# Two scratch halves instead of one for the GELU of a gated feed-forward stage, in a kernel whose list order follows from its buffers

## The chip, the cores and the metric

The kernel runs on all 8 cores of one Trainium2 chip, one launch, each core on its own share of the rows. The metric is the device time in microseconds (us) of the slowest core. Of the five engines of a core, PE (TensorE) multiplies matrices, ACT (ScalarE) evaluates functions such as GELU, DVE (VectorE) does elementwise work, POOL (GpSimd) and SP (SyncE) here mostly issue DMA transfers. Each engine works through its own list of instructions in order.

## The reference, cut to what matters

Two layers of attention and feed-forward. The change lies in the feed-forward half of the first layer's windowed block, which runs twice (DEPTH = 2):

```
h = shift_token(x)
h = (h - mu) / sqrt(var + 1e-05) * lg + lb
h = h @ w1 + b1                      # 1024 -> 2 x 2730
a, g = split(h, 2)
h = a * gelu(g)
x = x + h @ w2 + b2                  # 2730 -> 1024
```

## The kernel before

**Stages.** The kernel is a row of stages, each closed by a barrier over all engines. The feed-forward stage, `emit_l0ffn_ffn`, is one function called twice, once for 25 tiles of 128 tokens and once for 17. It takes the tiles in blocks of four: 6 full blocks and a block of one tile in the first call, 4 full blocks and a block of one tile in the second, 12 blocks in all.

**One block.** The block's tokens are loaded, normalised, and transposed into `hTf` (8 pieces of 128 features by up to 512 tokens; the trace calls its memory `xhT`). Then comes the first product, in 22 chunks `cc` of 128 hidden features (the last has 42). For each chunk two weight pieces of 256 KB are loaded by SP from DRAM: the value weights into `w1a_buf` (the trace calls it `wqk_buf`, L1036) and the gate weights into `w1g_buf` (L1040), both from `w1_st` (`w_st` in the trace). Each buffer has two halves, chosen by `cc % 2`. Eight matmuls sum the value part into a half of `PS_MM` (L1050) and eight the gate part into a half of `PS_S` (L1056), again chosen by `cc % 2`. ACT then writes GELU of the gate part to `junk` (L1062), and DVE multiplies the value part with it into `pT_g` (L1067; the trace calls it `PTA`). After the 22 chunks a second product (L1085) runs over `pT_g` with weights loaded in 128 KB pieces into `w2_buf`, in two halves of the output.

**What sets the order.** The order on the engines is not the order of the code. Class `K` notes for each operation which keys (names of buffers or their halves) it reads and writes, and derives whom it must wait for: a reader waits for the last writer, a writer for the last writer and for all readers since. `finalize` gives each operation a level, one more than the highest level of those it waits for, and sorts every engine's list by level, by code order within a level (L121). So a key that is shared or split changes not only waits but also the place of every later operation in the lists of PE and SP. With the waits shown, a list names the semaphores: `c_sync_w1a0` is the landing of value weights in half 0, `c_sync_w1g1` that of gate weights in half 1, `tns`, `scl`, `vec` are counts of finished operations of PE, ACT and DVE.

**The chunks go in pairs.** As both halves are free at a block's start, chunks 0 and 1 have equal levels, and from there an even chunk E and the odd chunk O after it advance nearly in step through the whole block: 11 pairs, 10 changes from one pair to the next. Below, gE0 to gE7 are the eight gate matmuls of the even chunk of a pair, aE0 to aE7 its value matmuls, gO and aO those of the odd chunk; GE, AE, GO, AO are the four weight loads. A load of the next pair waits for the last matmul (7) that reads the same half in this pair. Where the lag of O behind E comes from: before the change `junk` is one key, so the GELU of O waits for DVE's product of E, and every later level of O is two higher than that of E.

Of the kernel before, what the change touches and what calls it, by code (L numbers as in the profile page):

```python
# [10 lines left out]
AF = mybir.ActivationFunctionType  # L11
# [154 lines left out]
def build_nc(n_stages=N_STAGES, dbg=None):  # L166
    nc = bass.Bass("TRN2", target_bir_lowering=False)
    k = K()
# [55 lines left out]
    with contextlib.ExitStack() as ctx:  # L224
# [5 lines left out]
        def ps(name, shape, dt):  # L230
# [29 lines left out]
        junk = sb("junk", [TIL, D], F32)  # L260
        cst = sb("cst", [TIL, 4], F32)
        junk2s = sb("junk2s", [TIL, D], F32) if spy_out is not None else None
        ynorm = sb("ynorm", [TIL, D], F32)
# [12 lines left out]
        b1a_col = sb("b1a_col", [TIL, 22], F32)  # L276
# [45 lines left out]
                      writes=["cst"])  # L322
        k.op("vector", lambda e: e.memset(hT_ring[:, 0, :], 0.0),
             writes=[("hT", 0)])
        k.op("vector", lambda e: e.memset(hT_ring[:, 1, :], 0.0),
             writes=[("hT", 1)])
# [100 lines left out]
        for bi, tiles in enumerate(blocks):  # L427
# [10 lines left out]
            for ii, j in enumerate(tiles):  # L438
# [3 lines left out]
                    reads=[("XW", j % XWN), "statm", "stati"], writes=[("a", ii)])  # L442
# [9 lines left out]
            for ni in range(16 if _ph >= 2 else 0):  # L452
# [4 lines left out]
                      writes=[("wqk", wring)])  # L457
                psr = ni % 4
                for d in range(8):
# [4 lines left out]
                        reads=[("wqk", wring), ("xhT", ring)],  # L464
                        writes=[PSQ1K[psr]])
# [4 lines left out]
                    reads=["SMBq", "SMBf"], writes=[PSQ1K[psr]])  # L470
                if ni < 8:
# [4 lines left out]
                        reads=[PSQ1K[psr], "cst"], writes=["qT"])  # L476
                else:
# [3 lines left out]
                        reads=[PSQ1K[psr]], writes=["kT"])  # L481

            for ii, j in enumerate(tiles if _ph >= 3 else []):
                for nh in range(2):
                    psr = (ii * 2 + nh) % 4
                    for d in range(8):
# [6 lines left out]
                            reads=[("xhT", ring), "wv"], writes=[PSQ1K[psr]])  # L493
# [4 lines left out]
                        reads=["SMBq", "SMBf"], writes=[PSQ1K[psr]])  # L498
                    if (ii * 2 + nh) % 2 == 0:
# [3 lines left out]
                            reads=[PSQ1K[psr]], writes=["v"])  # L503
                    else:
# [4 lines left out]
                            reads=[PSQ1K[psr]], writes=["v"])  # L509
# [8 lines left out]
            for ii, j in enumerate(tiles if _ph >= 5 else []):  # L518
                for g in range(4):
                    psr = g % 2  # L520
                    for hh in range(4):
# [8 lines left out]
                            reads=["kT", "qT"], writes=[("PSS", psr)])  # L530
# [5 lines left out]
                        reads=[("PSS", psr), "causalT"], writes=["sT"])  # L536
                    for hh in range(4):
# [8 lines left out]
                            reads=["sT", "v", "stsb"], writes=[("PSO", bank)])  # L546
# [6 lines left out]
                            reads=["qT", "stsb"], writes=[("PSO", bank)])  # L553

                for h in range(16):
# [6 lines left out]
                        reads=["ktok", "v"], writes=["PSST"])  # L562
                k.op("vector", lambda e: e.tensor_tensor(
                    state_acc[:], state_acc[:], PS_ST[:], op=ALU.add),
                    reads=["PSST", "stacc"], writes=["stacc"])
                k.op("vector", lambda e: e.tensor_copy(state_sb[:], state_acc[:]),
                    reads=["stacc"], writes=["stsb"])
# [65 lines left out]
                if _ph < 84:  # L633
# [6 lines left out]
                    writes=["stati"])  # L640
# [336 lines left out]
        def emit_l0ffn_ffn(l, y_done, out_stream, q_lo):  # L977
# [7 lines left out]
            for tiles in chunks4(q_lo, NT):  # L985
# [47 lines left out]
                for cc in range(22):  # L1033
                    wdt = 42 if cc == 21 else TIL
                    wr = cc % 2
                    k.dma("sync", "w1a%d" % wr, w1a_buf[:, wr, :, 0:wdt],  # L1036
                          w1_st[l, :, cc * TIL:cc * TIL + wdt]
                          .rearrange("(a p) b -> p a b", p=TIL),
                          writes=[("wqk", wr)])
                    k.dma("sync", "w1g%d" % wr, w1g_buf[:, wr, :, 0:wdt],  # L1040
                          w1_st[l, :, 2730 + cc * TIL:2730 + cc * TIL + wdt]
                          .rearrange("(a p) b -> p a b", p=TIL),
                          writes=[("w1g", wr)])
                    pa = PS_MM[:, 0, :] if cc % 2 == 0 else PS_MM[:, 1, :]
                    pak = ("PSMM", 0) if cc % 2 == 0 else ("PSMM", 1)
                    pg = PS_S[:, 0:512] if cc % 2 == 0 else PS_S[:, 512:1024]
                    pgk = ("PSS", 0) if cc % 2 == 0 else ("PSS", 1)
                    for d in range(8):
                        k.op("tensor", lambda e, d=d, cc=cc, wr=wr, wdt=wdt,
                             bcol=bcol, pa=pa: e.matmul(  # L1050
                            pa[0:wdt, 0:bcol],
                            w1a_buf[:, wr, d, 0:wdt], hTf[:, d, 0:bcol],
                            start=(d == 0), stop=(d == 7)),
                            reads=[("wqk", wr), "hTf"], writes=[pak])
                        k.op("tensor", lambda e, d=d, cc=cc, wr=wr, wdt=wdt,
                             bcol=bcol, pg=pg: e.matmul(  # L1056
                            pg[0:wdt, 0:bcol], w1g_buf[:, wr, d, 0:wdt],
                            hTf[:, d, 0:bcol], start=(d == 0), stop=(d == 7)),
                            reads=[("w1g", wr), "hTf"],
                            writes=[pgk])  # L1060
                    k.op("scalar", lambda e, cc=cc, wdt=wdt, bcol=bcol, pg=pg:
                         e.activation(  # L1062
                        junk[0:wdt, 0:bcol], pg[0:wdt, 0:bcol], AF.Gelu,
                        bias=b1g_col[0:wdt, cc:cc + 1], scale=1.0),
                        reads=[pgk, "b1g"], writes=["junk"])
                    k.op("vector", lambda e, cc=cc, wdt=wdt, bcol=bcol, pa=pa:
                         e.scalar_tensor_tensor(  # L1067
                        pT_g[0:wdt, cc, 0:bcol], pa[0:wdt, 0:bcol],
                        b1a_col[0:wdt, cc:cc + 1], junk[0:wdt, 0:bcol],
                        op0=ALU.add, op1=ALU.mult),  # L1070
                        reads=[pak, "b1a", "junk"], writes=PT_KEYS)
                PSB = [PS_MM[:, 0, :], PS_MM[:, 1, :],
                       PS_S[:, 0:512], PS_S[:, 512:1024]]
                PSK = [("PSMM", 0), ("PSMM", 1), ("PSS", 0), ("PSS", 1)]
# [659 lines left out]
```

How the kernel before makes its waits and increments, by code:

```python
    def finalize(self):  # L108
# [30 lines left out]
        for e in ENGINES:  # L139
            water = {}
            for i in order[e]:
                o = self.ops[i]
                for d in sorted(o["deps"], key=lambda d: semval[d]):
                    s, v = semname[d], semval[d]
                    if water.get(s, 0) >= v:
                        continue
                    water[s] = v
                    queues[e].append(
                        lambda en, s=s, v=v: en.wait_ge(self.semh[s], v))
                inc = 16 if o["ch"] is not None else 1
                queues[e].append(
                    lambda en, o=o, s=semname[i], inc=inc:
                    o["fn"](en).then_inc(self.semh[s], inc))
        return queues, sems, semname, semval
# [1420 lines left out]
            @block.sync  # L1575
            def _(sync):
                for fn in queues["sync"]:
                    fn(sync)
                for s, v in fin:
                    sync.wait_ge(k.semh[s], v)
```

## Time and profile before

| | |
|---|---|
| median of 3 runs | 11083.28 us (11079.08 to 11094.19) |
| the profiled execution | 11142.6 us, its span 11141.1 us on core 0 |
| PE busy | 5493.4 us, 49% of the span |
| ACT busy, DVE busy | 1576.7 us (14%), 3157.0 us (28%) |
| DMA | 584.17 MB moved, mean 52 GB/s |
| full blocks of the stage, first product | from about 4340 to 6095 us and 7870 to 8930 us of the span, with other work between |

The profiled execution is the slowest core of one run with the profiler on; a time of the trace is a place in that execution. An engine's idle time is put down to what released it; where several releases were needed, to the last. The granted clock of PE is given as a share of full speed: 1.00 is 2.4 GHz, 0.50 is 1.2 GHz, a value between is a mix over the stretch. Matmul records can be missing here and there.

### The profile page before, as it was taken

The numbers are of one execution on the slowest core, as the hardware profiler recorded it, in microseconds if no ns is written. First come the engines' busy times: TensorE is split into PE (matmuls) and PEld (weight loads), VectorE is DVE, ScalarE is ACT, GpSimd is POOL, SyncE is SP. The second block draws the span as 40 slices with busy tenths as digits, with TensorE's granted clock in tenths as the row PEclk, the third lists the DMA queues.
The fourth block names the chain that finished last, engine by engine and source line by source line (L and its number), as shares of the span: only waits on it lengthen the run. The fifth ranks groups of instructions, "written<-read, shape, count | busy, mean of one in ns | idle before, by whom it ended". The sixth has DMA issues, their size and how long they took to land.

```text
span 11141.1 us, 104847 instructions; the slowest of 8 cores (11024.9 to 11141.1 us)
## 1 busy us (share of the span) xinstructions
PE 5493.4 (49%) x21766; PEld 2188.1 (20%) x22064; DVE 3157.0 (28%) x6070; ACT 1576.7 (14%) x3276; POOL 410.4 (4%) x627
## 2 busy tenths in 40 slices
PE   5554566634555554444665425554544442555533
PEld 2211222211222221111221112221211120122211
DVE  2111222215445452111011034444111102344323
ACT  1000000101222221000000002221000001233222
POOL 1111100010000000000000000000000000000000
PEclk7666666656555556777776555555777765655556
DMA  4444422130000002222322310000233235211121
GB/s 74 78 84 83 88 35 35 31 55 23 18 20 19 16 8 62 72 71 73 81 65 68 90 37 19 18 20 27 65 75 77 73 85 138 30 26 27 23 54 57
DMA packets 989949, 584.17 MB, mean 52 GB/s; under 512 B 808530, under 2 KB 915922, under 8 KB 989136
## 3 DMA queue, kind: packets, MB, share of 16 engines
q1 hardware_dynamic: 699696, 399.94, 13.5%
q0 software_dynamic: 289696, 177.51, 10.4%
q8 instruction: 264, 4.33, 0.2%
q14 instruction: 293, 2.40, 0.1%
HBM read 547.17 MB, written 128.97 MB: 61 GB/s over the span
## 4 chain that ended last, share of the span: by engine, by line
PE 37%; DMA 30%; issue 12%; DVE 12%; ACT 8%; SPq 1%; DVEq 0%; ACTq 0%; POOL 0%; POOLq 0%; PEldq 0%
DMA A2W<-XW 6%; DMA w_buf<-w_st 5%; PE PS_S L1056 4%; PE PS_MM L1050 4%; DMA wqk_buf<-w_l0a_qkvT 3%; DMA wqk_buf<-w_st 3%; DMA w1g_buf<-w_st 3%; DMA w1g_buf<-w_ffn_w 2%; PE PS_T L406 2%; ACT PTA L770 2%; DVE PTA L764 2%; PE PS_MM L1168 2%; PE PS_T L780 2%; PE PS_O L788 2%; PE PS_MM L1085 2%
## 5 line engine op out<-in xcount | busy, mean ns | idle before, releaser
L1056 PE MATMUL PS_S<-xhT,w1g_buf 128*128 128x512 bf16 (+2 forms) x2100 | 859.2, 416 | 296.5 <-DMA w1g_buf<-w_st 273.9
L1050 PE MATMUL PS_MM<-xhT,wqk_buf 128*128 128x512 bf16 (+3 forms) x2054 | 823.9, 410 | 153.9 <-DMA wqk_buf<-w_st 127.8
L1067 DVE SCALAR_TENSOR_TENSOR PTA<-PS_MM,b1a_col,junk 128x512 bf16<-128x512 f32 (+2 forms) x264 | 180.5, 684 | 1395.2 <-PE PS_MM L1050 1070.7
L1020 PE MATMUL PS_T<-identb_s,o_tok 128*128 128x128 bf16 x336 | 88.7, 264 | 982.4 <-DVE o_tok L1016 874.1
L780 PE MATMUL PS_T<-identb_s,PTA 128*128 128x128 bf16 x1680 | 465.3, 277 | 160.4 <-ACT PTA L770 97.8
L1085 PE MATMUL PS_MM<-w_buf,PTA 128*128 128x512 bf16 (+1 forms) x946 | 340.1, 433 | 392.9 <-DMA w_buf<-w_st 358.2
L788 PE MATMUL PS_O<-v_blk,EXT 128*128 128x64 bf16 x1680 | 366.9, 218 | 301.6 <-DVE EXT L784 261.3
L770 ACT ACTIVATE PTA<-PTA,stat 128x640 bf16<-128x640 f32 x336 | 277.9, 827 | 1155.5 <-PE PS_T L780 858.1
L406 PE MATMUL PS_T<-identb_s,a_tile 128*128 128x128 bf16 x488 | 129.0, 264 | 563.9 <-DVE a_tile L955 241.8
L461 PE MATMUL PS_S<-xhT,wqk_buf 128*128 128x512 bf16 (+1 forms) x567 | 212.6, 502 | 368.1 <-DMA wqk_buf<-w_l0a_qkvT 365.9
L406 PE MATMUL PS_T<-identb_s,o_tok 128*128 128x128 bf16 x528 | 143.1, 271 | 484.2 <-ACT o_tok L1149 248.0
L1062 ACT ACTIVATE junk<-PS_S,b1g_col 128x512 f32<-128x512 f32 (+2 forms) x264 | 167.2, 633 | 1283.4 <-PE PS_S L1056 1188.7
L1050 PEld LDWEIGHTS PS_MM<-xhT,wqk_buf 128*128 128x128 bf16 (+1 forms) x2112 | 222.2, 105 | 581.0 <-issue 505.8
L1056 PEld LDWEIGHTS PS_S<-xhT,w1g_buf 128*128 128x128 bf16 (+1 forms) x2112 | 223.5, 106 | 555.2 <-issue 458.6
L1168 PE MATMUL PS_MM<-xhT,wqk_buf 128*128 128x512 bf16 (+1 forms) x628 | 228.9, 480 | 209.5 <-DMA wqk_buf<-w_l_k 105.3
L375 ACT ACTIVATE junk<-A2W 128x1024 f32<-128x1024 f32 x59 | 62.3, 1057 | 1750.0 <-DMA A2W<-XW 1589.5
L1085 PE MATMUL PS_S<-w_buf,PTA 128*128 128x512 bf16 (+1 forms) x860 | 293.5, 422 | 3.5 <-DVE A2W L1098 0.8
L379 DVE TENSOR_REDUCE stat<-A2W 128x1 f32<-128x1024 f32 x59 | 72.0, 1220 | 779.9 <-DMA A2W<-XW 719.4
L1098 DVE SCALAR_TENSOR_TENSOR A2W<-PS_MM,fpart_s,XW 128x512 f32<-128x512 f32 x44 | 31.3, 747 | 920.9 <-PE PS_MM L1092 920.9
L461 PE MATMUL PS_MM<-xhT,wqk_buf 128*128 128x512 bf16 (+1 forms) x561 | 208.6, 517 | 168.1 <-DMA wqk_buf<-w_l0a_qkvT 151.9
L767 DVE TENSOR_REDUCE stat<-PTA 128x1 f32<-128x640 f32 x336 | 275.5, 820 | 34.2
L788 PEld LDWEIGHTS PS_O<-v_blk,EXT 128*128 128x128 bf16 x1680 | 174.7, 104 | 543.0 <-issue 499.2
(264 smaller groups left out, 8759.7 us busy)
## 6 DMA issues: line engine op xcount, KB each, us to landing
wqk_buf<-w_st SPq DMA_DIRECT2D x252, 256.0 KB, 3.8
w1g_buf<-w_st SPq DMA_DIRECT2D x252, 256.0 KB, 3.7
w_buf<-w_st SPq DMA_DIRECT2D x504, 128.0 KB, 2.1
wqk_buf<-w_l0a_qkvT POOLq DMA_DIRECT2D x144, 256.0 KB, 5.0
XW<-x_d SPq DMA_DIRECT2D x67, 512.0 KB, 3.5
x_d<-XW POOLq DMA_DIRECT2D x66, 512.0 KB, 2.9
w1g_buf<-w_ffn_w POOLq DMA_DIRECT2D x96, 227.5 KB, 4.6
w_st<-w1g_buf SPq DMA_DIRECT2D x96, 227.5 KB, 2.5
```

The costliest lines, as they stand in the source:

```text
L406: k.op("tensor", lambda e, c=c: e.transpose(PS_T[:, c * TIL:(c + 1) * TIL], src_ap_fn(c), identb[:]), reads=list(src_reads) + ["identb"], ...
L461: bcols=bcols, ring=ring: e.matmul(PSQ1[psr][:, 0:bcols], wqk_buf[:, wring, d, :], xhT[:, ring, d, 0:bcols], start=(d == 0), stop=False),
L764: k.op("vector", lambda e, mk=mk, sl_=sl_: e.tensor_tensor(Sm[:], sl_[:, 0:640], mk, op=ALU.add), reads=skeys[h % 2] + [mkk], writes=["Sm"])
L767: k.op("vector", lambda e: e.reduce_max(stat2[:, 40:41], Sm[:], axis=AX.X, negate=True), reads=["Sm"], writes=["stat2"])
L770: k.op("scalar", lambda e: e.activation(Pm[:], Sm[:], AF.Exp, bias=stat2[:, 40:41], scale=1.0, accum_out=stat[:, 40:41]), reads=["Sm", "st ...
L780: k.op("tensor", lambda e, c=c: e.transpose(PS_T[:, c * TIL:(c + 1) * TIL], Pm[:, c * TIL:(c + 1) * TIL], identb[:]), reads=["Pm", "identb ...
L788: k.op("tensor", lambda e, t5=t5, jt=jt, h=h, j=j: e.matmul(PS_O[:, j % 2, h * 64:(h + 1) * 64], PT5[:, t5, :], v_roll[:, jt % 8, h * 64:( ...
L1050: bcol=bcol, pa=pa: e.matmul(pa[0:wdt, 0:bcol], w1a_buf[:, wr, d, 0:wdt], hTf[:, d, 0:bcol], start=(d == 0), stop=(d == 7)),
L1056: bcol=bcol, pg=pg: e.matmul(pg[0:wdt, 0:bcol], w1g_buf[:, wr, d, 0:wdt], hTf[:, d, 0:bcol], start=(d == 0), stop=(d == 7)),
L1067: e.scalar_tensor_tensor(pT_g[0:wdt, cc, 0:bcol], pa[0:wdt, 0:bcol], b1a_col[0:wdt, cc:cc + 1], junk[0:wdt, 0:bcol], op0=ALU.add, op1=ALU. ...
L1085: ti=ti: e.matmul(PSB[ti], pT_g[0:wdt, cc, ti * TIL:(ti + 1) * TIL], w2_buf[0:wdt, wr, :], start=(cc == 0), stop=False),
L1168: bcols=bcols, ring=ring: e.matmul(PS_MM[:, psr, 0:bcols], wqk_buf[:, wring, d, :], xhT[:, ring, d, 0:bcols], start=(d == 0), stop=(d == 7)),
```

## The change

The GELU result gets two places instead of one. They are the two halves of `ynorm`, a 128 x 1024 float32 buffer that this stage does not use otherwise, chosen by `cc % 2`, with a key each. The arithmetic, the sizes, the number of instructions and of loads stay as they are.

```
+ gp = cc % 2
+ gsc = ynorm[0:wdt, gp * 512:gp * 512 + bcol]
  k.op("scalar", ... e.activation(
-     junk[0:wdt, 0:bcol], pg[0:wdt, 0:bcol], AF.Gelu,
+     gsc, pg[0:wdt, 0:bcol], AF.Gelu,
      bias=b1g_col[0:wdt, cc:cc + 1], scale=1.0),
-     reads=[pgk, "b1g"], writes=["junk"])
+     reads=[pgk, "b1g"], writes=[("gsc", gp)])
  k.op("vector", ... e.scalar_tensor_tensor(
      pT_g[0:wdt, cc, 0:bcol], pa[0:wdt, 0:bcol],
-     b1a_col[0:wdt, cc:cc + 1], junk[0:wdt, 0:bcol],
+     b1a_col[0:wdt, cc:cc + 1], gsc,
      op0=ALU.add, op1=ALU.mult),
-     reads=[pak, "b1a", "junk"], writes=PT_KEYS)
+     reads=[pak, "b1a", ("gsc", gp)], writes=PT_KEYS)
```

The lists of ACT, DVE and POOL keep their order; in those of PE and SP places change in this stage and nowhere else. Two places follow, both from the first block.

PE before, at the change from the second pair to the third (L1050 are value matmuls, L1056 gate matmuls; the row that waits for `c_sync_w1g0` is gE0, `w1a0` aE0, `w1g1` gO0, `w1a1` aO0; the row behind gE0 is aO7 of the pair before):

```order
L1050 MATMUL PS_MM<-xhT,wqk_buf 128x512 [waits tns]
L1056 MATMUL PS_S<-xhT,w1g_buf 128x512 [waits tns]
L1056 MATMUL PS_S<-xhT,w1g_buf 128x512 [waits c_sync_w1g0,scl]
L1050 MATMUL PS_MM<-xhT,wqk_buf 128x512 [waits tns]
L1050 MATMUL PS_MM<-xhT,wqk_buf 128x512 [waits c_sync_w1a0,vec]
L1056 MATMUL PS_S<-xhT,w1g_buf 128x512 [waits tns]
L1050 MATMUL PS_MM<-xhT,wqk_buf 128x512 [waits tns]
L1056 MATMUL PS_S<-xhT,w1g_buf 128x512 [waits tns]
L1056 MATMUL PS_S<-xhT,w1g_buf 128x512 [waits c_sync_w1g1,scl]
L1050 MATMUL PS_MM<-xhT,wqk_buf 128x512 [waits tns]
L1056 MATMUL PS_S<-xhT,w1g_buf 128x512 [waits tns]
L1050 MATMUL PS_MM<-xhT,wqk_buf 128x512 [waits c_sync_w1a1,vec]
```

PE now, at the same place (`x3` stands for three like rows, the last of them aO7):

```order
L1050 MATMUL PS_MM<-xhT,wqk_buf 128x512 [waits tns] x3
L1056 MATMUL PS_S<-xhT,w1g_buf 128x512 [waits c_sync_w1g0,scl]
L1056 MATMUL PS_S<-xhT,w1g_buf 128x512 [waits c_sync_w1g1,scl]
L1050 MATMUL PS_MM<-xhT,wqk_buf 128x512 [waits c_sync_w1a0,vec]
L1056 MATMUL PS_S<-xhT,w1g_buf 128x512 [waits tns] x2
L1050 MATMUL PS_MM<-xhT,wqk_buf 128x512 [waits tns]
L1056 MATMUL PS_S<-xhT,w1g_buf 128x512 [waits tns]
L1050 MATMUL PS_MM<-xhT,wqk_buf 128x512 [waits c_sync_w1a1,vec]
```

The last value matmul of the odd chunk, aO7, stood behind gE0 of the next pair and now stands ahead of it; gO0 stood behind six matmuls that need only the E loads or the old pair, and now follows gE0 at once. From aO0 to gE7 of the same pair the list holds 16 matmuls before and 20 now; the pair has 32 either way.

SP before, the four loads at the same change and the first of the next:

```order
L96 DMA w1g_buf<-w_st 128x8x128 [waits c_sync_w1g0,tns]
L96 DMA wqk_buf<-w_st 128x8x128 [waits c_sync_w1a0,tns]
L96 DMA w1g_buf<-w_st 128x8x128 [waits c_sync_w1g1,tns]
L96 DMA wqk_buf<-w_st 128x8x128 [waits c_sync_w1a1,tns]
L96 DMA w1g_buf<-w_st 128x8x128 [waits c_sync_w1g0,tns]
```

SP now:

```order
L96 DMA w1g_buf<-w_st 128x8x128 [waits c_sync_w1g0,tns]
L96 DMA w1g_buf<-w_st 128x8x128 [waits c_sync_w1g1,tns]
L96 DMA wqk_buf<-w_st 128x8x128 [waits c_sync_w1a0,tns]
L96 DMA wqk_buf<-w_st 128x8x128 [waits c_sync_w1a1,tns]
L96 DMA w1g_buf<-w_st 128x8x128 [waits c_sync_w1g0,tns]
```

The order GE, AE, GO, AO became GE, GO, AE, AO; the `tns` count that AO waits for is that of aO7.

## Rows read from the trace of the kernel before

**Rows 1.** The page's span and its chain that ended last, by engine.
```profile
span 11141.1 us, 104847 instructions; the slowest of 8 cores (11024.9 to 11141.1 us)
...
PE 37%; DMA 30%; issue 12%; DVE 12%; ACT 8%; SPq 1%; DVEq 0%; ACTq 0%; POOL 0%; POOLq 0%; PEldq 0%
```
**Rows 2.** The page's costliest groups: the gate matmuls, idle time before them.
```profile
L1056 PE MATMUL PS_S<-xhT,w1g_buf 128*128 128x512 bf16 (+2 forms) x2100 | 859.2, 416 | 296.5 <-DMA w1g_buf<-w_st 273.9
```
**Rows 3.** Line L1062, the GELU: what ended ACT's idle time (us, times).
```profile
  DVE PTA L1067: 75.0, 67
```
**Rows 4.** SP's loads in one pair: start us, us, engine, line, operation.
```profile
4698.55 0.36 SPq L96 DMA_DIRECT2D w1g_buf<-w_st  x1
...
4702.83 0.36 SPq L96 DMA_DIRECT2D wqk_buf<-w_st  x1
4709.52 0.36 SPq L96 DMA_DIRECT2D w1g_buf<-w_st  x1
```
**Rows 5.** PE in that pair, in order of time.
```profile
4702.15 0.38 PE L1056 MATMUL PS_S<-xhT,w1g_buf 128*128 128x512 bf16 x1 [2.08 <-DMA w1g_buf<-w_st]
4702.37 0.38 PE L1050 MATMUL PS_MM<-xhT,wqk_buf 128*128 128x512 bf16 x1
...
4705.83 0.38 PE L1050 MATMUL PS_MM<-xhT,wqk_buf 128*128 128x512 bf16 x1 [0.69 <-DMA wqk_buf<-w_st]
4706.04 0.38 PE L1056 MATMUL PS_S<-xhT,w1g_buf 128*128 128x512 bf16 x1
```
**Rows 6.** Windows: from:to, length, engines' busy us (count), PEclk, DMA share, GB/s.
```profile
4698.55:4709.52 10.97, 7.54 (x33) 3.09 (x33) 1.50 (x2) 1.37 (x2) 0.00 (x0) 1.00 0.48 96
```
**Rows 7.** Windows of eight pairs each, one in every full block; their sum.
```profile
5968.57:6076.46 107.89, 81.62 (x252) 28.75 (x256) 12.01 (x16) 10.99 (x16) 0.00 (x0) 0.71 0.40 78
...
8511.00:8599.42 88.42, 64.50 (x253) 25.56 (x257) 12.01 (x16) 10.99 (x16) 0.00 (x0) 0.94 0.49 96
...
sum 976.92, PE 719.96 PEld 268.51 DVE 120.11 ACT 109.92 POOL 0.00; mean PE 72.00 PEld 26.85 DVE 12.01 ACT 10.99 POOL 0.00
```
**Rows 8.** Windows of the ten full blocks' first change of pair; their sum.
```profile
5634.49:5647.54 13.05, 9.07 (x27) 3.10 (x27) 1.50 (x2) 2.66 (x3) 0.00 (x0) 0.65 0.44 81
...
8187.65:8201.84 14.19, 9.11 (x28) 3.29 (x28) 1.50 (x2) 2.66 (x3) 0.00 (x0) 0.76 0.41 74
8498.98:8511.00 12.02, 7.72 (x28) 2.86 (x28) 1.50 (x2) 2.66 (x3) 0.00 (x0) 0.86 0.45 88
...
sum 128.68, PE 83.83 PEld 30.08 DVE 15.02 ACT 26.57 POOL 0.00; mean PE 8.38 PEld 3.01 DVE 1.50 ACT 2.66 POOL 0.00
```
**Rows 9.** SP and PE at two such first changes, in order of time.
```profile
4661.39 0.38 SPq L96 DMA_DIRECT2D wqk_buf<-w_st  x1
...
4667.65 1.10 PE L1056 MATMUL PS_S<-xhT,w1g_buf 128*128 128x512 bf16 x2
...
5303.88 0.38 SPq L96 DMA_DIRECT2D wqk_buf<-w_st  x1
...
5305.91 1.34 SPq L96 DMA_DIRECT2D w1g_buf<-w_st  x1
...
5308.85 0.42 PE L1056 MATMUL PS_S<-xhT,w1g_buf 128*128 128x512 bf16 x1 [4.27 <-DMA w1g_buf<-w_st]
...
5311.08 0.58 PE L1056 MATMUL PS_S<-xhT,w1g_buf 128*128 128x512 bf16 x1 [0.22 <-DMA w1g_buf<-w_st]
```
**Rows 10.** Windows of a one-tile block: its first change, then eight pairs.
```profile
6217.52:6228.26 10.74, 4.12 (x29) 2.82 (x28) 0.70 (x2) 2.03 (x4) 0.00 (x0) 0.65 0.49 98
6228.26:6310.94 82.68, 40.23 (x258) 26.70 (x257) 5.61 (x16) 5.86 (x16) 0.00 (x0) 0.50 0.52 102
```
**Rows 11.** The end of a first product and the start of the second.
```profile
4785.41 0.69 ACT L1062 ACTIVATE junk<-PS_S,b1g_col 128x512 f32<-128x512 f32 x1 [9.63 <-PE PS_S L1056]
...
4787.33 0.68 ACT L1062 ACTIVATE junk<-PS_S,b1g_col 42x512 f32<-42x512 f32 x1 [1.24 <-PE PS_S L1056]
...
4789.36 0.38 PE L1085 MATMUL PS_MM<-w_buf,PTA 128*128 128x512 bf16 x1 [1.81 <-DVE PTA L1067]
```

More of the change, by code:

```diff
@@ L1060, in emit_l0ffn_ffn @@
                             writes=[pgk])
-                    k.op("scalar", lambda e, cc=cc, wdt=wdt, bcol=bcol, pg=pg:
-                         e.activation(
-                        junk[0:wdt, 0:bcol], pg[0:wdt, 0:bcol], AF.Gelu,
+                    gp = cc % 2
+                    gsc = ynorm[0:wdt, gp * 512:gp * 512 + bcol]
+                    k.op("scalar", lambda e, cc=cc, wdt=wdt, bcol=bcol, pg=pg,
+                         gsc=gsc: e.activation(
+                        gsc, pg[0:wdt, 0:bcol], AF.Gelu,
                         bias=b1g_col[0:wdt, cc:cc + 1], scale=1.0),
-                        reads=[pgk, "b1g"], writes=["junk"])
-                    k.op("vector", lambda e, cc=cc, wdt=wdt, bcol=bcol, pa=pa:
-                         e.scalar_tensor_tensor(
+                        reads=[pgk, "b1g"], writes=[("gsc", gp)])
+                    k.op("vector", lambda e, cc=cc, wdt=wdt, bcol=bcol, pa=pa,
+                         gsc=gsc: e.scalar_tensor_tensor(
                         pT_g[0:wdt, cc, 0:bcol], pa[0:wdt, 0:bcol],
-                        b1a_col[0:wdt, cc:cc + 1], junk[0:wdt, 0:bcol],
+                        b1a_col[0:wdt, cc:cc + 1], gsc,
                         op0=ALU.add, op1=ALU.mult),
-                        reads=[pak, "b1a", "junk"], writes=PT_KEYS)
+                        reads=[pak, "b1a", ("gsc", gp)], writes=PT_KEYS)
                 PSB = [PS_MM[:, 0, :], PS_MM[:, 1, :],
```

## The prediction

> **What bounds the kernel now.** I read the page first: span, chain by engine [rows 1]. No engine is busy half the time; the chain is 37% PE and 30% DMA, so the question for this stage is what its matmuls wait for. The costliest groups answer it: the gate matmuls had 296.5 us of idle PE ahead of them, 273.9 of it ended by the landing of their weights [rows 2]. Then the view of line L1062, whose wait the change names: ACT was held back by DVE's product of the chunk before, 67 times and 75.0 us in all [rows 3]. That wait costs little: PE asks for the GELU's result only at the next use of the bank, a weight load later. So the wait removed is not the matter; the new places on PE and SP are.
>
> The timeline of one pair shows the loop they sit in [rows 4, 5]; the window of that pair has the granted clock at 1.00, its upper level [rows 6]. GE is issued at 4698.55 when gE7 has ended. PE runs the 7 matmuls that are left ahead of gE0 and stops; gE0 starts at 4702.15, 3.60 us after the issue. aO7 stands behind it, starts at 4702.37, and only its end lets SP issue AO, at 4702.83: 0.68 us. aO0 starts at 4705.83, 3.00 us later, having waited for that landing. From there 16 matmuls, one every 0.21 us (4705.83 to 4706.04), run to gE7, and the next GE goes out at 4709.52: 3.69 us. Sum 3.60 + 0.68 + 3.00 + 3.69 = 10.97 us, the window's length [rows 6]. So a pair is two loads in series and a run of matmuls, and PE idles in two pieces. Over ten full blocks the eight pairs measured in each take 976.92 / 80 = 12.21 us each [rows 7]; from the fastest block to the slowest the granted clock falls from 0.94 to 0.71 and the time goes from 88.42 to 107.89 us.
>
> **The change part by part.**
>
> *The GELU's wait* goes. While it lasts PE waits for weights in any case, so inside a block it is worth nothing. The exception is a block's end: the second product waits for DVE's last product, which waits for the last GELU, which waits for PE [rows 11]. gO7 comes two places after gE7 instead of seven, so the second GELU (start 4787.33) can follow the first at once (4785.41 + 0.69 = 4786.1), DVE's two products then follow each other, and the second product starts about 1.0 us sooner after gE7. 12 blocks: -12 us. GELU and product themselves are as long as before; their data only lie elsewhere.
>
> *The two serial loads become four loads in a burst.* gO7, aE7 and aO7 now all stand within five places behind gE7, ahead of PE's stop, so GE, GO, AE, AO go out one after the other and AO no longer waits for gE0. Only one place of the trace before has such a burst: the first change of pair in each block, where the chunks have not yet drawn apart. There the four issues take 5305.91 - 5303.88 = 2.03 us, the second load's matmul starts 4.97 us after the first issue and the fourth's 7.20 us after it, with 0.22 us of waiting for just that landing [rows 9]. In another block the fourth's matmul, the second of two that took 1.10 us from 4667.65, starts at about 4668.1, 6.7 us after the first issue [rows 9]. In the pair above aO0 started 7.28 us after the GE issue (4705.83 - 4698.55). So the four land hardly sooner than the two in series did. I take the fourth at 6.7 to 7.2 us.
>
> *The run after the last wait grows.* From aO0 to gE7 there are 20 matmuls instead of 16. At the upper clock that is 19 x 0.215 + 0.46 (the last one's length and the issue) = 4.55 us. A pair at clock 1.00: 6.7 to 7.2 + 4.55 = 11.25 to 11.75 us, against 10.97: +0.3 to +0.8.
>
> *The clock.* PE is nearly idle from about 1.1 us after the first issue to the third landing, with two single matmuls between, where now two stops of about 2 and 0.7 us have nine matmuls between them. The first changes show what that does: their ten windows have 128.68 / 10 = 12.87 us, at clocks of 0.65 to 0.86, where the steady pairs had 0.71 in the slowest block and 0.94 in the fastest, and this though 26 matmuls fall in them and not 32 [rows 8]. After the fourth landing 19 matmuls follow in those windows, 20 will in the new pair: one more at 0.215 / 0.76 = 0.28 us, 13.15 us. A part of that low clock belongs to the block's start, behind transposes at half clock, so I take 13.0 us: 0.8 more than 12.21. The ends are +0.3 (no more half-clock time than now) and 14.19 - 12.21 = +2.0 (the worst window of rows 8 in every pair). Below zero is the first rival.
>
> The Trainium skill, page "TensorE: Matmul & The Clock Gate", section "HAM oscillation — how this bites in real kernels", says that a matmul loop which stops for each weight transfer drops to the lower clock at every stop and starts each burst slow. By it every new pair would begin its 25 matmuls at 1.2 GHz, which is rival B below with its 11288 us; the clocks of rows 8 agree in part.
>
> *Sum.* Nine steady changes in each of ten full blocks: 90 x 0.8 = +72. The first change of each block: gO0 now precedes six matmuls of E that ran ahead of its landing, so 26 matmuls instead of 19 come after it; 7 x 0.28 = 2.0, ten times: +20 (bounds 7 x 0.215 = 1.5 and 7 x 0.43 = 3.0). The two one-tile blocks: the burst's window is 10.74 us and a steady pair 82.68 / 8 = 10.34 [rows 10], so about 0.3 each for 18 pairs and 1 for each first change: +7. Block ends: -12. Total 72 + 20 + 7 - 12 = +87 us. The profiled execution would go from 11142.6 to 11230; its clock and its DMA are those of one run, 59 us above the median of the runs shown, so I put the difference on the median: 11083 + 87 = 11170 us. With the ends: 27 + 15 + 7 - 12 = +37 (11120) and 180 + 30 + 7 - 12 = +205 (11288).
>
> Every core runs the same list and waits for no other, so the slowest core's time moves as one core's does.
>
> **Rivals.**
>
> *A. One wait instead of two: faster.* AO no longer stands behind GE's landing. If the four loads do not slow each other, each is there 3.0 us after its issue as AO was, AO goes out at +2.0, aO0 starts at 5.0, and a pair takes 5.0 + 4.55 = 9.55 us at full clock, 1.4 less: 90 x -1.4 - 12 = -138, 10945 us. It decides at a fourth landing of 10.97 - 4.55 = 6.4 us with an equal clock. For it: AO's 3.00 us when nothing else was in flight [rows 4, 5]. Against it: 6.7 and 7.20 us where the burst exists [rows 9], and a DMA share of 0.48 over the whole pair [rows 6], which would have to fit in half of it.
>
> The Trainium skill, page "DMA: Bandwidth & Descriptors", section "Rules for kernel authors", advises issuing transfers early and waiting late, as their fixed cost then overlaps. By that the burst would pay the fixed cost once where the two loads in series pay it twice, as in A; rows 9 do not bear it out.
>
> *B. The clock stays low: much slower.* PE's near idleness brings the clock to 0.5 at every change and it takes a good part of the run to come back. Price: +2.0 per pair as in the worst first change, +205 in all, 11288 us. For it: six of the ten first changes have a clock of 0.74 or less, down to 0.65. Against it: the other four have 0.76 to 0.86, and the mean of all is 12.87 us [rows 8].
>
> *C. An even trade: no change.* Landing and clock come out as now, the longer run after the last wait is paid by the shorter wait ahead of it, and only the block ends show: -12, 11071 us. That is also what comes if the new places mean nothing and the change is only the wait it names. For it: 6.7 + 4.55 is within 0.3 of 10.97. Against it: the first changes take 0.66 us more with six matmuls fewer.
>
> **How the numbers follow.** Forecast (two waits replaced by a burst that lands no sooner, at a lower clock; 11110 to 11220) 0.66, A 0.10, B 0.12, C 0.12. The predicted time is the forecast's. Within 0.2% (22 us, about what a measurement of this kernel tells from no change) lies C; faster is A; the forecast and B are slower: 0.10, 0.12, 0.78. The range goes from 11070, which takes C in and leaves A out, to 11255, in the lower half of B; about 0.17 stays outside.
>
> **What would show it.** In the changed trace: SP's issues in the order GE, GO, AE, AO within about 2 us; gE0 at some 3.6 us, gO0 at 4.5 to 5, aE0 at 5.5 to 6 after the first issue, each ended by its own landing; eight pairs of a full block at 100 to 108 us with a clock of 0.70 to 0.85. ACT's wait for DVE at L1062 near nothing, and the second product about 3 us after gE7. A pair under 11.5 us on average, or a fourth landing before 6.0 us, would prove the forecast wrong.

## The result, and the profile after

The kernel after takes 11271.45 us (median of 8 runs, 11244.85 to 11324.03), the kernel before 11090.7 us beside it (8 runs). The ratio is 1.0162, 95% interval 1.0142 to 1.0182: about 181 us slower, where the prediction had 87. The profiled execution of after took 11265.28 us; its slowest core is core 7. First the page: span, chain by engine, and the gate matmuls with the idle time ahead of them.

```profile
span 11263.7 us, 105187 instructions; the slowest of 8 cores (11202.8 to 11263.7 us)
...
PE 38%; DMA 29%; DVE 12%; issue 12%; ACT 7%; SPq 2%; DVEq 0%; ACTq 0%; POOL 0%; POOLq 0%; PEldq 0%
...
L1056 PE MATMUL PS_S<-xhT,w1g_buf 128*128 128x512 bf16 (+1 forms) x2112 | 909.1, 442 | 387.5 <-DMA w1g_buf<-w_st 387.4
```

Against [rows 1, 2] the shares hardly move. The waits for the gate weights rose from 273.9 to 387.4 us, and the gate matmuls themselves became longer, 416 to 442 ns in the mean. The wait that the change names is gone: ACT idles for PE alone ahead of the GELU, and not for DVE as in [rows 3].

```profile
  PE PS_S L1056: 1767.4, 131
  PE PS_MM L1050: 13.6, 1
```

The timeline of one steady pair of core 7 answers to [rows 4, 5]; the last row of SP is the next GE.

```profile
4742.87 0.98 SPq L96 DMA_DIRECT2D w1g_buf<-w_st  x2
...
4744.01 1.66 SPq L96 DMA_DIRECT2D wqk_buf<-w_st  x2
4746.30 0.55 PE L1056 MATMUL PS_S<-xhT,w1g_buf 128*128 128x512 bf16 x1 [2.12 <-DMA w1g_buf<-w_st]
4747.50 0.58 PE L1056 MATMUL PS_S<-xhT,w1g_buf 128*128 128x512 bf16 x1 [0.66 <-DMA w1g_buf<-w_st]
4748.71 0.59 PE L1050 MATMUL PS_MM<-xhT,wqk_buf 128*128 128x512 bf16 x1 [0.63 <-DMA wqk_buf<-w_st]
...
4750.37 0.63 PE L1056 MATMUL PS_S<-xhT,w1g_buf 128*128 128x512 bf16 x1
4750.80 0.63 PE L1050 MATMUL PS_MM<-xhT,wqk_buf 128*128 128x512 bf16 x1
...
4753.28 0.38 PE L1050 MATMUL PS_MM<-xhT,wqk_buf 128*128 128x512 bf16 x1
4753.50 0.38 PE L1056 MATMUL PS_S<-xhT,w1g_buf 128*128 128x512 bf16 x1
...
4756.55 0.36 SPq L96 DMA_DIRECT2D w1g_buf<-w_st  x1
```

SP issues GE, GO, AE, AO within 2.8 us. gE0, gO0 and aE0 start 3.43, 4.63 and 5.84 us after the first issue, each ended by its own landing. aO0 starts at 4750.80, 7.93 us after it, **and waits for nothing**: PE gets there late because from aE0 on the matmuls start 0.43 us apart (4750.37 to 4750.80), the lower clock level. Eleven of the 25 matmuls from aE0 to gE7 run so; from 4753.28 they start 0.22 us apart. Their durations say the same: 0.63 us, then 0.38.

Windows of core 7: the eight pairs of that block, then the sum over ten blocks, then the sum of the ten first changes; they answer to [rows 7] and [rows 8].

```profile
4703.08:4811.30 108.22, 77.59 (x258) 28.63 (x257) 12.01 (x16) 10.13 (x16) 0.00 (x0) 0.79 0.42 78
...
sum 1088.93, PE 789.56 PEld 289.07 DVE 120.09 ACT 101.68 POOL 0.00; mean PE 78.96 PEld 28.91 DVE 12.01 ACT 10.17 POOL 0.00
...
sum 147.10, PE 88.87 PEld 34.01 DVE 15.01 ACT 25.50 POOL 0.00; mean PE 8.89 PEld 3.40 DVE 1.50 ACT 2.55 POOL 0.00
```

A steady pair takes 1088.93 / 80 = 13.61 us. On the eight cores it is 13.61 to 13.71, mean 13.68 (each from its ten windows of eight pairs). Before, [rows 7] gave 12.21 us, but those are core 0's: cores 0 and 1 had 12.21 and 12.30, the other six 11.65 to 11.78, mean of all 11.86. So a pair costs 1.82 us more on the mean core and 1.48 on core 0. First changes went from 12.78 to 14.85 us (means over all cores), and the one-tile blocks lost 0.9 us at their first change and under 0.1 a pair.

What sets cores 0 and 1 of before apart is a granted clock that is neither of the two levels. In four of their ten windows the trace grants them 0.81 for 68 to 83% of the time and 1.00 at no time. One pair of core 0 has 0.81 throughout, and its matmuls start 0.26 us apart, between the 0.22 and the 0.43 of the two levels:

```profile
5343.31:5354.84 11.53, 8.88 (x32) 3.28 (x32) 1.50 (x2) 1.37 (x2) 0.00 (x0) 0.81 0.44 92
...
5350.64 0.44 PE L1056 MATMUL PS_S<-xhT,w1g_buf 128*128 128x512 bf16 x1
5350.91 0.44 PE L1050 MATMUL PS_MM<-xhT,wqk_buf 128*128 128x512 bf16 x1
```

So a clock between 0.50 and 1.00 need not be a mix of these two: the 0.71 of [rows 7] is 0.50 for 31% and 0.81 for 68% of its window. Over the ten windows cores 0 and 1 had 0.81 for a third of the time, the other six cores for 0 to 9% of it.

The block end on core 0 answers to [rows 11].

```profile
4806.47 1.26 ACT L1064 ACTIVATE ynorm<-PS_S,b1g_col 128x512 f32<-128x512 f32 x2 [13.14 <-PE PS_S L1056]
...
4809.42 0.38 PE L1087 MATMUL PS_MM<-w_buf,PTA 128*128 128x512 bf16 x1 [1.34 <-DVE PTA L1069]
```

The two GELUs follow each other, and the second product starts 2.95 us after the first of them (before 4789.36 - 4785.41 = 3.95): the forecast gain of 1.0 us. Over the full blocks of all cores the mean goes from 3.86 to 2.79 us. Summed on the mean core: 90 x 1.82 + 10 x 2.07 + 3 - 12 x 1.0 = 175 us; the spans of the two profiled executions differ by 174 us in the mean of the eight cores (11068.6 to 11242.6).

### The profile page after: what moved, and what is told of

It is laid out like the page before. It is cut to its first block, busy times and chain, and to the rows that moved or that the text cites. A ratio compares the mean times of both kernels' runs of the same rounds, so it can differ in the third digit from the quotient of the medians.

```text
span 11263.7 us, 105187 instructions; the slowest of 8 cores (11202.8 to 11263.7 us)
## 1 busy us (share of the span) xinstructions
PE 5628.4 (50%) x22064; PEld 2211.4 (20%) x22064; DVE 3154.5 (28%) x6070; ACT 1564.8 (14%) x3276; POOL 411.1 (4%) x627
## 4 chain that ended last, share of the span: by engine, by line
PE 38%; DMA 29%; DVE 12%; issue 12%; ACT 7%; SPq 2%; DVEq 0%; ACTq 0%; POOL 0%; POOLq 0%; PEldq 0%
DMA A2W<-XW 6%; DMA w_buf<-w_st 5%; PE PS_MM L1050 4%; DMA wqk_buf<-w_st 4%; PE PS_S L1056 4%; DMA wqk_buf<-w_l0a_qkvT 3%; DMA w1g_buf<-w_ffn_w 2%; PE PS_T L406 2%; ACT PTA L770 2%; DVE PTA L764 2%; PE PS_MM L1170 2%; PE PS_T L780 2%; PE PS_MM L1087 2%; PE PS_O L788 2%; PE PS_S L461 2%
## 5 line engine op out<-in xcount | busy, mean ns | idle before, releaser
L1056 PE MATMUL PS_S<-xhT,w1g_buf 128*128 128x512 bf16 (+1 forms) x2112 | 909.1, 442 | 387.5 <-DMA w1g_buf<-w_st 387.4
L1050 PE MATMUL PS_MM<-xhT,wqk_buf 128*128 128x512 bf16 (+3 forms) x2112 | 866.8, 420 | 117.6 <-DMA wqk_buf<-w_st 84.0
L1069 DVE SCALAR_TENSOR_TENSOR PTA<-PS_MM,b1a_col,ynorm 128x512 bf16<-128x512 f32 (+2 forms) x264 | 180.5, 684 | 1525.9 <-PE PS_MM L1050 1354.3
L1087 PE MATMUL PS_MM<-w_buf,PTA 128*128 128x512 bf16 x968 | 343.6, 430 | 395.3 <-DMA w_buf<-w_st 372.2
L1056 PEld LDWEIGHTS PS_S<-xhT,w1g_buf 128*128 128x128 bf16 x2112 | 236.5, 112 | 710.8 <-issue 604.3
L1064 ACT ACTIVATE ynorm<-PS_S,b1g_col 128x512 f32<-128x512 f32 (+2 forms) x264 | 153.6, 631 | 1421.4 <-PE PS_S L1056 1407.5
L1050 PEld LDWEIGHTS PS_MM<-xhT,wqk_buf 128*128 128x128 bf16 (+1 forms) x2112 | 231.7, 110 | 540.6 <-issue 431.2
L877 PE MATMUL PS_MM<-wv_res,EXT 128*128 128x512 bf16 x448 | 170.3, 436 | 222.4 <-DMA woT_res<-w_ffn_wo 197.6
```

The costliest lines, as they stand in the source:

```text
L1050: bcol=bcol, pa=pa: e.matmul(pa[0:wdt, 0:bcol], w1a_buf[:, wr, d, 0:wdt], hTf[:, d, 0:bcol], start=(d == 0), stop=(d == 7)),
L1056: bcol=bcol, pg=pg: e.matmul(pg[0:wdt, 0:bcol], w1g_buf[:, wr, d, 0:wdt], hTf[:, d, 0:bcol], start=(d == 0), stop=(d == 7)),
L1069: gsc=gsc: e.scalar_tensor_tensor(pT_g[0:wdt, cc, 0:bcol], pa[0:wdt, 0:bcol], b1a_col[0:wdt, cc:cc + 1], gsc, op0=ALU.add, op1=ALU.mult),
L1087: ti=ti: e.matmul(PSB[ti], pT_g[0:wdt, cc, ti * TIL:(ti + 1) * TIL], w2_buf[0:wdt, wr, :], start=(cc == 0), stop=False),
```

## Experiments

Two theories at the start. *Order:* the new places on PE and SP cost the time, through the clock above all. *Wait:* the buffers or the removed wait cost it. Later ones ask which landing counts, and whether four loads can be hidden at all.

**1. The named part alone, and the order alone.** In the first kernel the GELU has its two buffers and doesn't wait, and the old dependency counts only when the levels are worked out:

```diff
-                for d in o["deps"]:
+                for d in o["deps"] | o.get("lvl", set()):
...
-                        reads=[pgk, "b1g"], writes=[("gsc", gp)])
+                        reads=[pgk, "b1g"], writes=[("gsc", gp)],
+                        lvl=[t_stt])
```

> The change's named part alone: the GELU writes two halves of ynorm in turn and no longer waits for DVE's product, but PE's and SP's lists are word for word those of the kernel before. Theory (the order of PE and SP is the cause): the wait and the place of the data are worth nothing, and since gO7 is seven places behind gE7 as before, not even the block ends gain; 11080 to 11100 us, ratio to before 0.998 to 1.002; eight pairs on the slowest core as before, about 97.7 us. Rival (the two buffers or the wait itself, not the order, cost the time): about 11270 us, ratio 1.016.

Measured: 11129.87 us against 11123.87, ratio 1.0001 (0.9991 to 1.0011).

The second has it the other way round, one `junk`, with a wait that doesn't count for the level:

```diff
-                for d in sorted(o["deps"], key=lambda d: semval[d]):
+                for d in sorted(o["deps"] | o.get("soft", set()), ...):
...
-                    gsc = ynorm[0:wdt, gp * 512:gp * 512 + bcol]
+                    gsc = junk[0:wdt, 0:bcol]
...
+                        soft=[t_stt])
```

> The other half: PE's and SP's lists are those of the kernel after, but the GELU writes the one junk buffer and waits for DVE's product of the chunk before, as in the kernel before. Theory (order): as after, 11265 to 11290 us, ratio to before 1.016 to 1.018 (up to 12 us above after, where the wait costs a piece of the block ends); eight pairs 108 to 110 us. Rival (buffers or wait): 11090 us, ratio 1.00.

Measured: 11285.02 us, ratio 1.0139 (1.0121 to 1.0158). The time is where the theory put it; the ratio is lower than after's because before itself took 11124 us in these runs. The sums of the ten eight-pair windows on the slowest core show the two kinds of pair, first the named part alone (12.12 us each), then the order alone (13.77 us):

```profile
sum 969.46, PE 710.98 PEld 264.09 DVE 120.07 ACT 109.96 POOL 0.00; mean PE 71.10 PEld 26.41 DVE 12.01 ACT 11.00 POOL 0.00
```

```profile
sum 1101.84, PE 799.27 PEld 291.23 DVE 120.10 ACT 110.21 POOL 0.00; mean PE 79.93 PEld 29.12 DVE 12.01 ACT 11.02 POOL 0.00
```

So in the old order the wait and the buffers are worth nothing, and the new order alone brings the whole loss. Only the gain at the block ends needs both: with the order alone the second product starts 3.64 to 3.82 us after the first GELU (means of the cores), in after 2.74 to 2.91, so 0.9 us of the 1.0 is the removed wait's. What PE's list and SP's list each contribute was not taken apart.

**2. Work for PE during the burst.**

```diff
+                def warm(n, after):
+                    for _ in range(n if nt_b == 4 else 0):
+                        k.op("tensor", lambda e: e.matmul(
+                            PS_ST[:], identb[:], hTf[:, 0, :], ...),
+                            reads=["hTf", "identb"], waits=[after])
...
+                    if cc >= 2 and cc % 2 == 0:
+                        warm(9, tk[("a", cc - 1, 6)])
```

(and 4 each ahead of gO0 and aE0)

> The kernel after with extra matmuls on PE in the ten full blocks: at each change of pair 9 ahead of gE0, 4 between gE0 and gO0, 4 between gO0 and aE0, all of data that is there, into a PSUM bank whose content nobody reads, so that PE has work while the loads are under way. The loads, their order and their issue times stay. Theory (most of the loss is the clock: PE stands near idle during the burst, and the run that follows begins at the lower level): the run from aE0 goes at the upper level, a steady pair takes 11.2 to 11.7 us and not 13.6, eight pairs 90 to 94 us, and the whole 11040 to 11110 us, ratio to before 0.996 to 1.002. Rival 1 (the loads land later than before and the longer run costs, the clock is little of it): pairs 13.2 to 13.8, 11250 to 11300 us. Rival 2 (the extra work itself delays what waits behind it): over 11300 us.

Measured: 11130.45 us, ratio 1.0001 (0.9990 to 1.0011): the whole loss is gone, though the loads and their order are those of after and PE has 17 matmuls more per pair. One pair, then the sum over 80, on core 0:

```profile
4683.84:4695.38 11.54, 10.93 (x50) 4.60 (x50) 1.50 (x2) 1.27 (x2) 0.00 (x0) 1.00 0.51 92
...
sum 950.55, PE 887.35 PEld 365.22 DVE 120.12 ACT 101.57 POOL 0.00; mean PE 88.74 PEld 36.52 DVE 12.01 ACT 10.16 POOL 0.00
```

The granted clock is 1.00 and a pair takes 11.88 us, 0.2 above the range expected (11.77 to 11.99 on the eight cores, mean 11.86). The loads did not land sooner: on the six cores whose records are complete aE0 starts 6.09 to 6.32 us after the first issue, in after 5.96 to 6.20. What differs is the run behind it: aO0 1.1 us after aE0 where after needs 2.05, and of the 24 steps from aE0 to gE7 hardly one is over 0.3 us (0.02 to 0.11 a pair) where after has 9.2 to 10.0. From aE0 to gE7 that is 5.2 us instead of 7.0 to 7.2; less the 0.1 by which aE0 starts later here, it is the 1.8 us a pair that after loses to the lower clock level. The total is 20 us above what was expected: up to 0.3 us in each of 90 pairs, and first changes of 12.9 to 14.3 us (means of the cores), where the 17 matmuls stand ahead of the first wait.

**3. The pair of before at the upper clock.** The same filling, 9, 3 and 3 matmuls, in the kernel before (diff as above, other places).

> The kernel before, its order kept, with extra matmuls on PE in the ten full blocks as in the filled version of after: 9 ahead of gE0, 3 ahead of aE0, 3 ahead of aO0 at each change of pair, into a PSUM bank nobody reads. It gives the pair of before at the upper clock, to stand beside 11.88 us, the mean pair that the filled version of after measured on core 0. Theory (the change costs two things: a little in the burst and the longer run, and more in the clock): the pair of before goes from 12.0 to 10.9 to 11.3 us, 90 x about -0.9, so 11030 to 11070 us where before has 11124, ratio 0.991 to 0.996; then about 0.8 of the change's 1.8 us per pair is landing and run, and 1.0 is clock. Rival (all of the change's loss is clock): the pair comes to 11.8 to 12.0 us, ratio 0.998 to 1.002, as before loses nothing to its clock.

Measured: 11095.28 us, ratio 0.9994 (0.9973 to 1.0014): the total missed. The trace shows why it can't decide. Sums over 80 pairs and a window of each, on core 4 and on core 3 of the same execution:

```profile
4650.56:4738.97 88.41, 85.75 (x371) 35.85 (x377) 12.01 (x16) 10.99 (x16) 0.00 (x0) 1.00 0.49 96
...
sum 900.50, PE 856.73 PEld 358.75 DVE 120.14 ACT 109.92 POOL 0.00; mean PE 85.67 PEld 35.87 DVE 12.01 ACT 10.99 POOL 0.00
...
5305.29:5406.42 101.13, 100.59 (x377) 39.09 (x376) 12.02 (x16) 11.00 (x16) 0.00 (x0) 0.81 0.42 84
...
sum 982.81, PE 968.46 PEld 383.68 DVE 120.10 ACT 109.95 POOL 0.00; mean PE 96.85 PEld 38.37 DVE 12.01 ACT 10.99 POOL 0.00
```

From the third block on cores 0 to 3 were granted 0.81 to 0.93, on core 3 with PE busy 100.59 of 101.13 us; no run here shows why, and the slowest core sets the time. Cores 4 to 7 had 1.00 in all ten blocks and took 11.26, 11.32, 11.49 and 11.52 us a pair, mean 11.39. So the theory's pair is nearly met (10.9 to 11.3) and the rival's is not. On the same cores 4 to 7 a pair of before takes 11.72 us, one of after 13.67 and one of the filled after 11.88. At the upper clock, then, the order of after costs 0.5 us more (landing and the longer run). Clock is the rest: before lost 11.72 - 11.39 = 0.3 us a pair to it and after loses 13.67 - 11.88 = 1.8. Of the 1.95 us that the change costs a pair on these cores, 1.5 are clock. These traces were not taken side by side, and the pair of before varied between executions (mean of all cores 11.86 in the first, 12.0 with the named part alone). The runs bear the 0.3 out: in four of the ten, every core had a mean clock of 0.655 or more, and these took 11069 to 11078 us where before beside them took 11103; 90 x 0.33 is 30 us. The 54 to 94 us expected were too much.

Why the low level costs before so little is in its own trace. There too the matmuls from aE0 on start at the lower level, in 38 to 45 of 80 pairs on each of six cores (in after in 76 to 80). A pair of core 7, aE0 to aO0:

```profile
5313.91 0.58 PE L1050 MATMUL PS_MM<-xhT,wqk_buf 128*128 128x512 bf16 x1 [0.56 <-DMA wqk_buf<-w_st]
5314.29 0.63 PE L1056 MATMUL PS_S<-xhT,w1g_buf 128*128 128x512 bf16 x1
...
5317.19 0.38 PE L1050 MATMUL PS_MM<-xhT,wqk_buf 128*128 128x512 bf16 x1 [0.41 <-DMA wqk_buf<-w_st]
```

The slow matmuls run while AO is still under way, and here aO0 waits for it all the same. From aE0 to aO0 such pairs take 3.0 to 3.1 us in the mean, the pairs of the filled kernel 2.8: little is lost. In after no matmul behind aE0 waits for a load, so the five steps to aO0 take 2.05 us instead of 1.1, and the pair pays the difference.

**4. Which landing sets the end.** PE's list stays; AO goes out only after gO0:

```diff
+                        if cc >= 5 and cc % 2 == 1 and d == 0:
+                            k.ops[t_ao]["soft"] = {t_g}
```

> The kernel after, PE's list word for word as it is; the one edit is that the fourth load of a steady change, AO, is issued only after gO0 has run, about 3.3 us later than in after, so that it lands some 8.2 to 8.6 us after the first issue and not at about 7. It tests which landing sets the end of a pair. The trace of after says the third: from aE0, 5.84 us after the first issue, PE goes on at 0.43 us a matmul, reaches aO0 only at about 8.0 and waits for nothing there. By that AO's 3.3 us cost 0 to 0.5 us a pair: ratio to before 1.013 to 1.021, pairs 13.6 to 14.2. By the prediction's step (the fourth landing is the last wait, then 20 matmuls) the pair grows by the 1.2 to 1.6 us that AO lands later: pairs 14.9 to 15.3, ratio 1.026 to 1.031.

Measured: 11417.23 us, ratio 1.0255 (1.0239 to 1.0270), between the two, at the lower edge of the second. A pair of core 2 (14.67 us), GE's issue to aO0:

```profile
4749.49 0.99 SPq L96 DMA_DIRECT2D w1g_buf<-w_st  x2
...
4750.62 4.30 SPq L96 DMA_DIRECT2D wqk_buf<-w_st  x2
...
4755.11 0.58 PE L1051 MATMUL PS_MM<-xhT,wqk_buf 128*128 128x512 bf16 x1 [0.63 <-DMA wqk_buf<-w_st]
...
4757.71 0.58 PE L1051 MATMUL PS_MM<-xhT,wqk_buf 128*128 128x512 bf16 x1 [0.31 <-DMA wqk_buf<-w_st]
```

Now aO0 does wait. Over 80 pairs on each of six cores it starts 8.76 to 8.90 us after the first issue, in after 8.01 to 8.27. AO was issued 3.4 us later and landed 1.9 us later (8.5 to 8.7 us after the first issue, in after 6.6 to 6.8), which cost aO0 0.8 us. The pair grew by 1.1 us (13.68 to 14.78); the other 0.3 us came behind it, with 10.9 to 12.4 long steps instead of 9.2 to 10.0 (the wait is one of them). So in after the fourth landing has a good 1 us to spare (the filled kernel reaches aO0 at 7.2 to 7.4 us and waits there in at most 3 of 80 pairs), and the pair hangs on the third landing and on the pace behind it. Theory one had that right and left out that a new stop costs clock as well.

**5. Loads one at a time.** Added waits order each chunk as 8 value matmuls and then 8 gate matmuls, chunk after chunk:

```diff
-                            reads=[("wqk", wr), "hTf"], writes=[pak])
+                            reads=[("wqk", wr), "hTf"], writes=[pak],
+                            waits=[tk.get(("g", cc - 1, 7))])
+                    for d in range(8):
...
-                            writes=[pgk])
+                            writes=[pgk],
+                            waits=[tk[("a", cc, 7)]])
```

> The kernel after with added waits that order PE's list alone: each chunk runs its 8 value matmuls and then its 8 gate matmuls, one chunk after the other, so the four weight buffers come free one at a time, a quarter of a pair apart, and each load has three quarters of a pair to land. All the matmuls are those of after. Theory (the cost is that all four loads go out together, when PE has nothing left to do): the loads lie beside matmuls, a pair takes 6.9 to 8 us, 32 x 0.216 = 6.9 being the bound by PE, and the time falls by 400 to 550 us: 10550 to 10690 us. Rival (the loads need their 12 to 13 us per pair whatever the order, the queue or the shared memory being the bound): pairs of 11 us or more, 11000 to 11200 us.

Measured: 12462.8 us, ratio 1.1197 (1.1180 to 1.1215), far off both. PE on core 6, two matmuls in a row with the weight load between, and a pair's window:

```profile
4810.72 0.10 PEld L1058 LDWEIGHTS PS_MM<-xhT,wqk_buf 128*128 128x128 bf16 x1 [0.63 <-issue]
4810.76 0.58 PE L1058 MATMUL PS_MM<-xhT,wqk_buf 128*128 128x512 bf16 x1 [0.15 <-PE PS_S L1066]
4811.46 0.10 PEld L1058 LDWEIGHTS PS_MM<-xhT,wqk_buf 128*128 128x128 bf16 x1 [0.63 <-issue]
4811.49 0.58 PE L1058 MATMUL PS_MM<-xhT,wqk_buf 128*128 128x512 bf16 x1
```

```profile
4810.69:4834.15 23.46, 18.07 (x31) 3.36 (x32) 1.50 (x2) 1.37 (x2) 0.00 (x0) 0.50 0.22 46
```

Each matmul waits for the one before it (same bank, one dependency each), and they start 0.73 us apart at a clock of 0.50: 32 x 0.733 = 23.46. The loads have long landed by then. In the list of after the bank's previous matmul is three or four places back (for aO7 alone it is the one just before). So the same order ran once more without PE's waits for its own work:

```diff
                     s, v = semname[d], semval[d]
+                    if not o.get("own", True) and s == self.esem[e]:
+                        continue
...
+                            waits=[tk.get(("g", cc - 1, 7))], own=False)
```

> The phased order once more (each chunk 8 value matmuls, then 8 gate matmuls, chunk after chunk), but without PE's waits for its own preceding matmul: in the phased version with them each matmul came 0.733 us after the one before, whatever the loads did, 32 x 0.733 = 23.47 us per pair on every core, so it did not test the loads. Theory (the loads cost when they go out together and nothing is left for PE): now a pair takes 6.9 to 8.5 us, first changes too, total 10550 to 10720 us, ratio to before 0.948 to 0.964. Rival 1 (four loads need 11 to 12 us per pair in whatever order): 11000 to 11130 us. Rival 2 (the 0.733 us is the time of a matmul that follows one into the same bank, wait or no wait): as the version with the waits, 12460 us.

Measured: **10501.04 us, ratio 0.9465 (0.9442 to 0.9488)**, better than both kernels and than the 10550 to 10720 us expected; pairs of the one-tile blocks fell too, from 9.8 to 5.6 us. Core 5, part of a pair, then windows of that pair and of its block:

```profile
4615.42 0.36 SPq L96 DMA_DIRECT2D w1g_buf<-w_st  x1
...
4616.87 1.89 PE L1062 MATMUL PS_S<-xhT,w1g_buf 128*128 128x512 bf16 x8
4617.12 0.36 SPq L96 DMA_DIRECT2D wqk_buf<-w_st  x1
...
4618.60 1.89 PE L1054 MATMUL PS_MM<-xhT,wqk_buf 128*128 128x512 bf16 x8
4618.85 0.36 SPq L96 DMA_DIRECT2D w1g_buf<-w_st  x1
```

```profile
4615.42:4622.30 6.88, 6.88 (x34) 3.11 (x33) 1.50 (x2) 1.36 (x2) 0.00 (x0) 1.00 0.78 155
...
4615.42:4671.04 55.62, 55.52 (x258) 24.88 (x257) 12.02 (x16) 10.98 (x16) 0.00 (x0) 1.00 0.78 153
```

A buffer comes free every 1.73 us, each load has some 5 us to land and takes 3.2 to 3.3 (medians of the page), PE hardly stops, the clock stays at 1.00 and a pair takes 6.9 us. The DMA moves 153 GB/s, twice what it did: it was never the bound at 12 or 13.6 us.

Two controls. The kernel after without own waits, its order kept (the same `own=False`, no added waits):

> The kernel after, PE's and SP's lists word for word as they are, but the value and gate matmuls do not wait for PE's own preceding matmuls. It takes apart the two edits of the phased version that ran in 10501 us (order, and own waits gone). Theory (four banks take turns in the order of after, so the own waits are long met; the burst and the clock cost): no gain, pairs 13.4 to 13.8, 11255 to 11295 us, ratio to before 1.013 to 1.018. Rival (the own waits are what makes PE slow there, and the phased order gained by their removal): pairs under 12.5, under 11150 us.

Measured: 11275.64 us, ratio 1.0133 (1.0116 to 1.0150); pairs 13.61 to 13.78 (means of the cores). The own waits cost nothing there (in the one-tile blocks about 0.5 us a pair), so the gain is the order's. And the phased kernel with the wait of before (`junk` in both places):

> The phased order without own waits, as in the version that ran in 10501 us (ratio 0.9465), but the GELU writes the one junk buffer and waits for DVE's product, as in the kernel before. It asks what the change's named part is worth where PE, not the loads, sets the pair. Theory (a GELU and a product take 0.69 + 0.75 us, and a chunk takes 3.46 us of PE, so the wait is over long before the next GELU): nothing, 10480 to 10530 us, ratio 0.944 to 0.949. Rival (with PE as the bound the wait now shows): over 10560 us.

Measured: 10507.53 us, ratio 0.9434 (0.9418 to 0.9450). The named wait is worth nothing here either.

## Why the prediction was right in direction and wrong in size

*The named wait is worth nothing inside a block, 1.0 us at its end:* right; experiment 1, the phased control, and the block end (where the gain needs the new order as well).

*Burst, order of the issues, landings:* right. gE0, gO0 and aE0 were forecast at 3.6, 4.5 to 5 and 5.5 to 6 us; the pair shows 3.43, 4.63 and 5.84. Rival A fell: AO lands 6.6 to 6.8 us after the first issue, 0.7 sooner than in before (7.3 to 7.6), but A needed aO0 ahead of 6.4, and it starts at 8.0 or later.

*A pair at the upper clock, +0.3 to +0.8:* right, about 0.5 (experiments 2 and 3), though not by the wait that was named, as the next step shows.

*The run after the last wait, with the clock (+0.8 in all):* **this step failed**, in two terms. First, it took the fourth landing, 6.7 to 7.2 us, for the last wait and counted 20 matmuls from there. The last wait is the third landing, and five matmuls stand between it and aO0. At the upper level they take 1.1 us and reach aO0 at 7.2 to 7.4, just behind the fourth landing (6.8 to 6.9), so the forecast for a fast pair came out right for the wrong reason. At 0.43 us they take 2.05: aO0 starts 8.01 us after the issue on core 7 (mean of 80 pairs). The 19 steps behind it take 13.14 - 8.01 = 5.13 us, 0.27 each, and 0.28 was forecast. The clock itself was forecast too (0.70 to 0.85; 0.75 to 0.79 measured on core 7). The pair is 13.68 and not 13.0: 90 x 0.68 = 61 us; eight pairs take 108.1 to 112.7 us where 100 to 108 were forecast. The same slow start lies in before, where the wait for AO covers it (experiment 3); the prediction did not ask what the old wait had been hiding. Second, the base: 12.21 us was core 0's pair in one execution in which its span lay 83 us above the mean of the other seven. For a third of the time of its windows it had been granted 0.81, which the prediction, taking a value between the two levels for a mix of them, had no term for; in after core 0 had 0.81 at no time there, and its pair grew by 1.48 us, not 1.82. Against 11.86 that is 90 x 0.35 = 31 us. The sentence that the slowest core's time moves as one core's does went with it: core 0 grew by 90 us and core 7 by 218. Putting a difference taken from that execution on a median 59 us lower made the forecast too low; on its own time it would have read 11230. First changes (+2.07 each, forecast 2.0) and block ends held, the one-tile blocks gave +3 and not +7. 87 + 61 + 31 + 1 - 4 = 176, the 175 found above but for rounding.

*Rival B, the clock stays low, 11288 us:* nearest to the result, in part by luck, as its +2.0 was one window's excess over the same base of 12.21. Its mechanism is there: on the six cores 9.2 to 10.0 steps of the 24 behind aE0 at the lower level, in the mean of 80 pairs. The argument against it, that first changes had a mean of 12.87 us, weighed too much: their windows hold 26 matmuls, and a mean clock of 0.75 can hide a start at 0.5 (the two matmuls of 1.10 us in [rows 9] are from such a start).

The Trainium skill, page "TensorE: Matmul & The Clock Gate", section "HAM oscillation — how this bites in real kernels", says that a loop that stops for each transfer begins every burst at the low clock. The trace of after agrees (0.43 us a matmul from aE0), and filling the stops with matmuls took it away (clock 1.00 over 80 pairs).

## What to carry to other kernels

When a buffer edit shifts levels, diff the instruction lists first: here the buffers were worth nothing and the shift 1.6%. Buffers that are used in lockstep come free together, so their loads go out in a burst with nothing left to run; order the work so that they come free one at a time, and the same loads hide (6.9 us a pair instead of 12 to 13.7). A wait can hide a slow start; an edit that takes the wait away brings it out. After a stop, count the matmuls behind the last wait at the pace that PE has then, and take the base from all cores, not from the slowest of one execution, whose clock may differ from the others'.

## What the hardware did that was not expected

- A matmul that waits for the one just before it starts 0.73 us after it (0.58 us long, clock 0.50), and PE, busy 18.07 of 23.46 us, was not granted more; the same matmuls without the wait start 0.216 us apart at 1.00.
- With the filling in before, cores 0 to 3 were granted 0.81 for much of eight blocks (core 3 nearly throughout) with PE busy up to 99% of the time; cores 4 to 7, at the same work, were at 1.00, and the phased kernel, as busy, was so in all blocks but one on each of two cores. In before core 0 had 0.81 over whole pairs with PE busy 77% of the time. No run here shows what brings it.
- The two cores with 0.81 make the spread of before: pairs of 12.21 and 12.30 us against 11.65 to 11.78 on the other six; after, all eight lie within 13.61 to 13.71.
